# Softmax weights of 24 head groups split in natural layout and transposed by DMA, keys through one fp32 copy, and the natural context made by DMA transposes

### Which function is being tuned?

```python
# x (8,128,256), ctx (8,128,128), 16 heads of 128, MLP 2048
x = x + xattn(layernorm(x), ctx)        # q = h@Wq, k = c@Wk, v = c@Wv; q, k rms-normed per head
                                        # softmax(q k^T / sqrt(128)) v, then @ Wo
x = x + ffn(layernorm(x))               # 4-bit weights: out = (gelu(h@Wg) * (h@Wu)) @ Wd
```

### What was edited?

1. Weights of groups 6 to 29: ScalarE makes the high half of `pn` in natural layout (`p_nat`), VectorE the low half, and SyncE issues one DMA transpose of both into `pt_ring`; `mix` waits for its landing. Groups 0 to 5, 30 and 31 stay on PE. The factor S_P moves into the reciprocal sums, by one more 128x4 instruction per group on VectorE (`scale_sums`).
2. Keys of groups 6 to 31: VectorE writes all four normalised heads as fp32 (`kn_part`, twice as wide), ScalarE copies them to the high half, and VectorE subtracts for the low half. Before, two heads went straight from PSUM and two through the fp32 copy.
3. The natural context is no longer loaded and split; four DMA transposes turn the split halves of `ct`.
4. The second layernorm's normalisation moves from VectorE to GpSimd, and the order of the pieces is new on every engine, in the prologue and in the loop.

```diff
+        P_FROM, P_TO = 6, 30
+            def turn_ctx(n, a, b):
+                sp.wait_ge(lo_done["ct_b" if a else "ct_a"], 1)
+                src, dst = ((ct_hi, cx_hi), (ct_lo, cx_lo))[n]
+                sp.dma_start_transpose(dst[:, CD * a:CD * b].rearrange("p (b c) -> p b c", c=CD),
+                                       src[:, T * a:T * b]).then_inc(cx_in["cx_b" if a else "cx_a"], 16)
...
             load_wq(0)
+            turn_ctx(0, 0, 2)
             load_wq(1)
             load_wk(3)
+            load_x()
             load_wq(2)
-            load_x()
             load_wo(0)
             load_wv()
+            load_wq(3)
+            load_wo(1)
             load_ct(2, B)
-            load_wq(3)
-            load_cx(2, B)
-            load_wo(1)
-            load_cx(0, 2)
+            turn_ctx(0, 2, B)
+            turn_ctx(1, 2, B)
+            turn_ctx(1, 0, 2)
...
-                sp.wait_ge(k_part_lo, t + 1 - DMA_KEYS)
+                sp.wait_ge(k_dve_lo, t + 1 - DMA_KEYS)
...
+            def turn_weights(t):
+                sp.wait_ge(pn_lo, t + 1 - P_FROM)
+                sp.wait_ge(mixed, t - 1)
+                sp.dma_start_transpose(
+                    pt_ring[:, t % 2, :, :].rearrange("p w (h n) -> p (w h) n", h=HG),
+                    p_nat(t).rearrange("p w n -> p (w n)")).then_inc(p_landed[t % 2], 16)
...
             for t in range(DMA_KEYS, NS):
                 turn_keys(t)
+                if on_queue(t - 4):
+                    turn_weights(t - 4)
...
+            def weights_natural_high(t):
+                act.wait_ge(p_normed, t + 1)
+                wait_weights(act, t - 2)
+                nc.scalar.activation(p_nat(t)[:, 0, :], pn[:, t % 2, :], ACT.Copy).then_inc(pn_hi, 1)
...
-                act.wait_ge(kn_hi, t + 1 - DMA_KEYS)
-                nc.scalar.activation(k_nat(t)[:, 0, 256:512], k_full(t), ACT.Copy).then_inc(k_part_hi, 1)
...
-                for out_v, h in ((heads(k_nat(t)[:, 0, :])[:, 0:2, :], slice(0, 2)),
-                                 (k_full(t).rearrange("p (h n) -> p h n", h=2), slice(2, 4))):
-                    ins = nc.vector.tensor_tensor(out_v, heads(k_bank(t)[:, :])[:, h, :],
-                                                  k_rstd[:, t % 4, h].unsqueeze(2).broadcast_to([P, 2, D]), ALU.mult)
-                ins.then_inc(kn_hi, 1)
-
-            def keys_natural_low(t):
...
+                ins = nc.vector.tensor_tensor(heads(k_full(t)), heads(k_bank(t)[:, :]),
+                                              k_rstd[:, t % 4, :].unsqueeze(2).broadcast_to([P, HG, D]), ALU.mult)
                 ins.then_inc(k_normed, 1)
...
+                nc.vector.tensor_tensor(k_nat(t)[:, 1, 0:512], k_full(t)[:, 0:512], k_nat(t)[:, 0, 0:512],
+                                        ALU.subtract).then_inc(k_dve_lo, 1)
...
+            def scale_sums(t):
+                dve.wait_ge(exps, t + 1)
+                need(dve, p_normed, t - 3)
+                nc.vector.tensor_tensor(rden[:, t % 4, :], den[:, t % 4, :], p_inv[:, :], ALU.mult).then_inc(den_scaled, 1)
...
+            def weights_natural_low(t):
+                dve.wait_ge(pn_hi, t + 1 - P_FROM)
+                nc.vector.tensor_tensor(p_nat(t)[:, 1, :], pn[:, t % 2, :], p_nat(t)[:, 0, :],
+                                        ALU.subtract).then_inc(pn_lo, 1)
```

More of the change, by code:

```diff
@@ L146, in xattn_ffn @@
         x_in = [sem(f"x_in{i}") for i in range(2)]
-        W_NAMES = ("ct_a", "wk0", "wq0", "wk1", "wq1", "wk2", "wq2", "wk3", "wq3", "cx_a", "ct_b", "cx_b",
+        W_NAMES = ("ct_a", "wk0", "wq0", "wk1", "wq1", "wk2", "wq2", "wk3", "wq3", "ct_b",
                    "wv", "wo0", "wo1")
         w_in = {n: sem(f"{n}_in") for n in W_NAMES}
+        cx_in = {n: sem(f"{n}_in") for n in ("cx_a", "cx_b")}
         gains_in, codes_in = sem("gains_in"), sem("codes_in")
@@ L165, in xattn_ffn @@
         eps_set, kn_hi, k_part_hi, k_part_lo = (sem(n) for n in ("eps_set", "kn_hi", "k_part_hi", "k_part_lo"))
+        den_scaled = sem("den_scaled")
+        k_dve_lo, pn_hi, pn_lo = sem("k_dve_lo"), sem("pn_hi"), sem("pn_lo")
+        p_landed = [sem(f"p_landed{i}") for i in range(2)]
         k_landed = [sem(f"k_landed{i}") for i in range(2)]
@@ L228, in k_full, with p_nat, on_queue, on_tensor @@
             return kn_part[:, t % 2, :]
+        P_FROM, P_TO = 6, 30
+        def p_nat(t):
+            return p_parts[:, 1024 * (t % 2):1024 * (t % 2) + 1024].rearrange("p (w n) -> p w n", w=2)
+        def on_queue(t):
+            return P_FROM <= t < P_TO
+        def on_tensor(t):
+            return valid(t) and not on_queue(t)
+        def turned_before(t):
+            return min(t, P_FROM) + max(t - P_TO, 0)
+        def wait_weights(eng, t):
+            if on_queue(t):
+                eng.wait_ge(p_landed[t % 2], 16 * ((t - P_FROM) // 2 + 1))
+            else:
+                need(eng, pt_lo, turned_before(t + 1))
         def wait_turned(eng, t):
@@ L364, in _ @@
                 turn_keys(t)
+                if on_queue(t - 4):
+                    turn_weights(t - 4)
                 if t % 3 == 0 and t // 3 - 2 < CH:
                     load_scales(t // 3 - 2)
+            for t in range(NS - 4, P_TO):
+                turn_weights(t)
             out_v = out.rearrange("(b t) n -> t b n", t=T)
@@ L401, in normalise_weights @@
                 pool.wait_ge(rden_done, t + 1)
[L402 removed]
+                if on_queue(t - 2):
+                    pool.wait_ge(pn_lo, t - 1 - P_FROM)
+                else:
+                    need(pool, p_turned, turned_before(t - 1))
                 nc.gpsimd.tensor_tensor(
@@ L495, in _ @@
             normalise_weights(6)
+            normalise_weights(7)
             query_root(8)
             square_low(9)
[L498 to L501, removed]
             for s in range(LEAD, LAST):
+                if valid(s + 2):
+                    key_root(s + 2)
+                if batch_end(s - 7):
+                    ln2_norm_tile((s - 7) // NG)
+                for c, n, h in pieces_at(s + 2):
+                    weights(c, n, P * h, P * h + P)
+                if valid(s):
+                    query_root(s)
+                if batch_end(s - 6):
+                    ln2_root((s - 6) // NG)
                 if valid(s + 1):
                     square_low(s + 1)
[L505 to L514, removed]
+                if valid(s - 1):
+                    normalise_weights(s - 1)
             ln2_root(B - 1)
+            ln2_norm_tile(B - 1)
             for c in range(2, CH):
@@ L632, in _ @@
             ln_high(0)
+            split("wq1")
             square_keys(1)
-            split("wq1")
             split("wk3")
+            square_queries(0)
+            queries_high(0)
             square_keys(2)
-            square_queries(0)
             keys_high(0)
-            queries_high(0)
             split("wq2")
+            square_queries(1)
+            queries_high(1)
             square_keys(3)
             keys_high(1)
[L643 to L646, removed]
             m_high(0)
+            split("wq3")
             m_high(1)
             exponentials(0)
+            queries_high(2)
+            m_high(2)
             square_queries(2)
-            queries_high(2)
-            split("wq3")
-            m_high(2)
+            keys_high(2)
             square_keys(4)
+            split("ct_b")
+            m_high(3)
+            m_high(4)
             keys_high(3)
-            m_high(3)
             exponentials(1)
+            square_queries(3)
             queries_high(3)
+            m_high(5)
+            square_keys(5)
+            exponentials(2)
             weights_high(0)
-            square_queries(3)
-            m_high(4)
             ln_high(1)
-            square_keys(5)
-            m_high(5)
+            queries_high(4)
+            square_queries(4)
             keys_high(4)
-            exponentials(2)
-            square_queries(4)
-            queries_high(4)
             m_high(6)
+            ln_high(2)
+            m_high(7)
             square_keys(6)
-            ln_high(2)
-            split("cx_a")
-            m_high(7)
             weights_high(1)
@@ L676, in _ @@
             square_queries(5)
+            mix_high(0)
             queries_high(5)
-            mix_high(0)
+            keys_high(5)
+            ln_high(3)
             square_keys(7)
-            keys_high(5)
             keys_part_high(6)
-            ln_high(3)
             exponentials(4)
-            queries_high(6)
+            weights_high(2)
+            mix_high(1)
+            square_queries(6)
             keys_part_high(7)
-            square_queries(6)
-            weights_high(2)
             square_keys(8)
             ln_high(4)
-            mix_high(1)
+            queries_high(6)
+            mix_high(2)
+            weights_high(3)
             exponentials(5)
-            weights_high(3)
             square_queries(7)
@@ L695, in _ @@
             ln_high(5)
```

(246 more changed lines are left out.)

236 lines of the change are left out of this document (77 added, 159 removed).

### What did one profiled run look like?

How to read it: one execution, slowest core, us unless ns; L and a number is a source line. 1 busy time by engine, 2 the same in 40 slices (tenths; PEclk the granted TensorE clock), 3 DMA queues, 4 the chain that set the end, 5 groups by cost and what they waited for, 6 DMA issues and landing times.

```text
span 337.0 us, 8291 instructions
## 1 busy us (share of the span) xinstructions
PE 314.2 (93%) x2972; PEld 229.7 (68%) x2972; DVE 272.7 (81%) x630; ACT 222.2 (66%) x559; POOL 216.6 (64%) x219
## 2 busy tenths in 40 slices
PE   0878998989999999998899999999999999999995
PEld 0467876768888888887688966566665556665554
DVE  1999999999999999999999898983478557743353
ACT  3798998898999999998799985133424233323221
POOL 1499987888798988897879877566045807550000
PEclk9999999999999999999999999999999999999999
DMA  6993704231454333333333300000000000000011
GB/s 169 394 393 90 329 2 110 43 72 37 77 78 85 74 81 64 76 70 81 62 81 65 64 2 0 0 3 0 3 0 2 0 0 2 0 2 0 0 64 62
DMA packets 37415, 23.07 MB, mean 68 GB/s; under 512 B 29184, under 2 KB 34432, under 8 KB 37120
## 3 DMA queue, kind: packets, MB, share of 16 engines
q1 hardware_dynamic: 36816, 22.29, 25.7%
q10 hardware_dynamic: 560, 0.26, 0.3%
HBM read 14.68 MB, written 1.05 MB: 47 GB/s over the span
## 4 chain that ended last, share of the span: by engine, by line
PE 53%; DVE 25%; issue 9%; POOL 5%; ACT 4%; DMA 3%; ACTq 0%; DVEq 0%; POOLq 0%
PE bank L1203 17%; PE bank L1205 16%; PE bank L1204 16%; DVE q_ring L862 3%; DVE kss L870 3%; DVE u_ring L879 2%; DVE bank L840 2%; DVE kn L827 2%; DMA gains<-gk 2%; DVE kn_part L819 2%; PE bank L1251 2%; DVE kn L819 1%; DVE kn L834 1%; POOL ffn L442 1%; DMA k_ring<-kn 1%
## 5 line engine op out<-in xcount | busy, mean ns | idle before, releaser
L442 POOL TENSOR_TENSOR ffn<-stage,sc_hi 128x512 f16<-128x512 f16 (+1 forms) x30 | 32.3, 1097 | 38.5 <-DVE stage L940 38.5
L561 ACT ACTIVATE prob<-bank,neg_top,q_rstd 128x128 f32<-128x128 f32 x128 | 56.8, 463 | 0.1
L613 ACT ACTIVATE prob<-bank 128x512 f32<-128x512 f32 x32 | 19.1, 596 | 53.4 <-PE bank L1205 53.4
L962 DVE SCALAR_TENSOR_TENSOR bank<-bank,prob 128x512 f32<-128x512 f32 x32 | 22.3, 697 | 34.0 <-ACT prob L613 34.0
L1203 PE MATMUL bank<-xt_hi,ffn 128*128 128x512 f16 x128 | 48.5, 379 | 0.0
L1204 PE MATMUL bank<-xt_lo,ffn 128*128 128x512 f16 x128 | 48.5, 379 | 0.0
L1205 PE MATMUL bank<-xt_hi,ffn 128*128 128x512 f16 x128 | 48.5, 379 | 0.0
L1203 PE MATMUL bank<-xt_hi,wq_hi 128*128 128x128 f16 x256 | 44.7, 219 | 1.6 <-DVE wq_lo L794 0.8
L414 POOL TENSOR_TENSOR k_rstd<-kss,mhalf 128x4 f32<-128x4 f32 x32 | 32.6, 1020 | 20.1 <-DVE kss L870 19.8
L1204 PE MATMUL bank<-xt_lo,wq_hi 128*128 128x128 f16 x256 | 44.7, 219 | 0.0
L1205 PE MATMUL bank<-xt_hi,wq_lo 128*128 128x128 f16 x256 | 44.6, 219 | 0.0
(11 more groups left out here) (119 smaller groups left out, 987.5 us busy)
## 6 DMA issues: line engine op xcount, KB each, us to landing
stage<-packed SPq DMA_DIRECT2D x1, 3072.0 KB, 11.1
stage<-scales SPq DMA_DIRECT2D x64, 48.0 KB, 2.1
stage<-wq SPq DMA_DIRECT2D x4, 512.0 KB, 9.1
stage<-wo SPq DMA_DIRECT2D x2, 1024.0 KB, 11.8
stage<-wk SPq DMA_DIRECT2D x4, 256.0 KB, 5.8
stage<-wv_t SPq DMA_DIRECT2D x1, 1024.0 KB, 11.5
out<-x_sb SPq DMA_DIRECT2D x8, 128.0 KB, 1.8
x_sb<-x SPq DMA_DIRECT2D x1, 768.0 KB, 10.2
```

Source lines behind the costliest of these rows:

```text
L442: ins = nc.gpsimd.tensor_tensor(dst[:, :, k], mags[:, :, k], sc[:, k].unsqueeze(1).broadcast_to([P, 2, b - a]), ALU.mult)
L561: ins = nc.scalar.activation(prob[:, t % 2, h], S_BANK[t % 2][:, h], ACT.Exp, scale=q_rstd[:, t % 4, i:i + 1], bias=neg_top[:, t % 4, i:i ...
L613: nc.scalar.activation(prob[:, u % 2, :], bank[GATE[u % 2]][:, :], ACT.Gelu_apprx_tanh, scale=1.0 / (S_F * S_X)).then_inc(gelued, 1)
L962: nc.vector.scalar_tensor_tensor(out=up[:, :], in0=up[:, :], scalar=S_I / (S_F * S_X), in1=prob[:, u % 2, :], op0=ALU.mult, op1=ALU.mult). ...
```

### What were the times without the change?

| | |
|---|---|
| median of 3 runs | 337.15 us (336.55 to 337.99) |
| the profiled execution's own time | 338.87 us |
| its span | 337.0 us |
| TensorE granted clock | 0.999 |
| busy: PE / VectorE / ScalarE / GpSimd | 314.2 / 272.7 / 222.2 / 216.6 us |
| chain that ended last: PE / DVE / issue / POOL / ACT / DMA | 53 / 25 / 9 / 5 / 4 / 3% |

### What did the forecast say?

Attention was taken as bound by VectorE and ScalarE at about 5.2 us a group, GpSimd about 5.0; 24 x 0.2 = 5 us plus 1 us for context splits gave 337.1 - 6 = 331 us, predicted 331.5, range 324 to 337.5.

### Faster or slower?

Change in run time: +4.7%.

The changed kernel takes 354.35 us (351.38 to 357.25), the kernel before 337.3 us (336.55 to 337.99); the ratio is 1.0474, with a 95% interval of 1.0436 to 1.0513. The change costs 16 us by this ratio and 17 us by the medians: one of the four runs, the one of 357.25 us, was in a slower state and is left out of the ratio. The predicted range was 324 to 337.5 us.

What follows compares the result with a forecast made beforehand.

Steps and rivals of the forecast that it cites:

- the DMA side has room: DMA queue, attention stage: a key transpose lands 3.1 us after issue; even one after the other two nearly fit a group.
- strongest way to the slower side: Weights' chain shares one queue with the keys: each group waits 0.3 us, giving 339 us; chance of slower 0.13.
- VectorE's work per group was to fall by 0.25 us: VectorE, attention: two 512-wide key instructions replace five narrower ones; net 0.25 us saved, a group about 5.2 us.
- The three terms put down: VectorE per group: 0.25 us saved on keys, 0.05 us added scaling, second norm's tile (0.41 us in four groups) leaving.
- the prediction's own tenth of a microsecond of overlap: VectorE key work: listed durations overlap by about 0.1 us each, so 0.25 us saved was counted, not 0.5.
- The added scaling: VectorE, each group: a small scaling instruction is added, at 0.05 us.
- GpSimd was to go from 4.8 to about 5.0 us a group: GpSimd, attention: takes the second norm's tile from VectorE; time a group rises from 4.8 to about 5.0 us.
- ScalarE's key copy: ScalarE, attention: copy grows from 256 to 512 columns, 0.41 to 0.60 us, making 5.2 us a group.
- The period was to fall by 0.2 us: Attention stage: time per group falls from about 5.4 to about 5.2 us; 24 x 0.2 = 5 us.
- The 1 us put down for the context's splits: Natural context's splits, gone from both engines, add 1 us of gain.
- PE was to give back time by losing the weights' transposes: PE, attention: four fp32 transposes, 0.44 us on the chain, leave 24 groups; PE could give back 11 us in all.
- the predicted gain of 6 us: Whole kernel: 5 us from the shorter group period plus 1 us from the context's splits.

Runs made afterwards that it cites:

- repaired kernel: Changed kernel with the transpose of the weights issued ahead of the key transpose in SyncE's loop: 338.82 us, ratio 1.0020 to the kernel before.

### Why was the prediction wrong: the queue was counted by its load, not by its order?

The prediction was 331.5 us, 6 us faster, with a chance of 0.13 on slower; measured were 354.35 us, 17 us slower by the medians and 16 us by the ratio.

**The main cause: the transpose of the weights stands in SyncE's in-order queue behind work that isn't ready or isn't urgent.** With the single edit that issues the weights' transpose ahead of the key transpose in the loop, the kernel took 338.8 us, 1.002 of the time before; that gives back 15 of the 16 us lost. Merging the eight small scale loads that held the same queue for 3.8 to 5.3 us in every third group gave 342.4 us by itself. PE's waits for the landing of the weights in the attention stage were 18.7 us in the changed kernel, 2.6 us with the weights first. In one traced group the weights were ready at 194.5 us and issued at 197.7 us, since the key transpose ahead of them waited for VectorE's remainder and then took 1.2 us to issue. The two edits together were not run.

The step that failed was "the DMA side has room: a key transpose lands 3.1 us after its issue, and even one after the other two nearly fit a group". The landing time was right (3.2 us measured), and the DMA engines had room. What was missing is the time from ready data to issue. The keys are turned about two groups ahead of their use and could wait; the weights are used one step of the pipeline later and could not. The prediction did name the right chain as its strongest way to the slower side, with 339 us; it put 0.3 us on each of 24 groups beyond the predicted period, where the loss on the same base was about 0.9 us (16.5 us more between the first key transpose and the gated layer than before, and the 6 us of gain that did not come). It left out that PE computes the next group's query sums only after the mix, so each stall delays the next group's softmax too.

**VectorE's work per group was to fall by 0.25 us**: it did not. (The three terms put down, 0.25 us less, 0.05 us more and 0.1 us less, add to 0.30.) The 512-wide product of the keys took the 0.68 us that were put down. The 512-wide remainder of the keys, which reads both operands from SBUF, took 1.0 us on average. Together they are 1.69 us as listed, against 1.92 us before; after the prediction's own tenth of a microsecond of overlap for each of the three instructions fewer, nothing is left. The added scaling is 0.19 us as listed, 0.09 us after the same overlap, where 0.05 us was put down. The remainder overlaps GpSimd's 512-wide work, and both lengthen: GpSimd's product of the weights went from 1.07 to 1.42 us, though nothing in it changed. With the weights first in the queue they were 1.39 and 0.99 us; with the key remainder then moved to another place on VectorE, they fell to 1.04 and 0.77 us, so the overlap is shown to be the cause of the lengths. Removing it brought no time back: that kernel took 341.5 us, more than the 338.8 us without the move, since the later remainder holds the key transposes, and what stands behind them, longer in SyncE's queue. The Trainium skill has this rule, SBUF — State Buffer, "Who interferes with whom": a VectorE instruction with two SBUF inputs contends with a GpSimd instruction that reads SBUF, and the order of issue decides which one is blocked. The trace agrees on the contention: in the changed kernel a remainder that began at 175.21 us and overlapped the product took 1.34 us and the product 1.48 us; in the next group they did not overlap and took 0.66 and 1.03 us.

**GpSimd was to go from 4.8 to about 5.0 us a group**: too small. Before, it was busy 68.6 of the 80 us from 100 to 180 us. The second norm's tile costs 1.27 us on GpSimd, where VectorE needed 0.41 us, so 0.32 us a group, and the product above 0.35 us. With the weights first, GpSimd was busy 19.6 to 19.9 of 20 us in four of the five stretches from 100 to 200 us, and some 70% of the chain of waits ran through it. ScalarE's key copy took 0.63 us, near the 0.60 us put down, and ScalarE was never full there (15.8 to 19.0 of 20 us).

**The period was to fall by 0.2 us, to about 5.2 us, set by ScalarE and VectorE with GpSimd just below**: this is where the expected gain went even with the queue in order. From the row maximum of group 10 to that of group 31 a group took 5.34 us before, 6.27 us in the changed kernel and 5.75 us with the weights first (in an execution 3 us above that kernel's median). The repaired kernel equals the kernel before largely because it enters this stretch ahead, with the row maximum of group 10 at 80.1 in place of 84.3 us. GpSimd alone does not set the time either: with the second norm's tile back on VectorE as well the time stayed at 338.9 us (1.0035, 1.0014 to 1.0056), a group took 5.50 us, and VectorE was busy 19.9 to 20.0 of 20 us from 100 to 180 us. Each edit that relieved GpSimd loaded VectorE or the queue, so that the two engines together hold the repaired kernel back is argued and not isolated. The 1 us put down for the context's splits was not measured by itself.

**PE was to give back time by losing the weights' transposes**: right in kind. With all weights transposed by PE and everything else as changed the kernel took 344.9 us, 1.8% or 6 us more than with DMA transposes issued in time. The 6 us are an upper bound for what the weights' move is worth, since about 3 us of them lie in groups 7 to 10, where the kernel with the weights on PE stalled for 2.4 us in an order not made for it. That it equals the predicted gain of 6 us is chance, because that gain was built of other terms. The rest of the change, in this order, costs up to 7 us (344.9 against 338.1 us), where a gain had been put down. How those 7 us divide among the context, the new order and the contention was not tried; putting the old keys back alone, with the queue still blocked, gave 355.0 us and does not tell.

### What carries over to other kernels?

When a transfer joins a queue that an engine serves in program order, write down for each entry when its data are ready and when its result is needed; a full queue and a badly ordered one look different only in the time between the end of the producer and the issue. The entry with the least slack goes first, and bulk loads with plenty of slack go in few DMAs (here one held the queue for 0.6 us, eight for 3.8 us or more). When an instruction is moved to SBUF operands or to GpSimd, cost it by what the other of VectorE and GpSimd does at that moment, not by its mean in the old place.

### What did the runs show of the hardware that was not expected?

Eight small DMAs of 48 KB issued back to back held SyncE for 3.8 to 5.3 us in the changed kernel, mostly 0.42 us each, with single ones up to 1.9 us; one DMA of the same 384 KB held it for 0.62 to 0.65 us. A DMA transpose of 128x1024 fp16 held it for 1.23 to 1.28 us in most cases and landed 3.0 to 4.9 us after its issue started.

With the stalls went a lower clock. The changed kernel's granted clock was 0.91 in the stretches 140 to 160, 180 to 200 and 200 to 220 us, where it was 1.00 before. After PE had waited 2.48 us, its 256-wide matmuls were twice as far apart. Timeline of PE, changed kernel, two matmuls of an undisturbed set, then two of the disturbed one:

```profile
181.94 0.27 PE L1243 MATMUL bank<-m_hi,u_ring 128*128 128x256 f16 x1
182.05 0.27 PE L1244 MATMUL bank<-m_lo,u_ring 128*128 128x256 f16 x1
...
189.71 0.42 PE L1243 MATMUL bank<-m_hi,u_ring 128*128 128x256 f16 x1
189.93 0.42 PE L1244 MATMUL bank<-m_lo,u_ring 128*128 128x256 f16 x1
```

The distance is 0.11 us in the first pair and 0.22 us in the second, the levels of 2.4 and 1.2 GHz. From the mix to the end of project_out PE took 3.5 us there (188.75 to 192.27) in place of 2.0 us (181.28 to 183.25). A mean of 0.91 over 20 us is 3.6 us at the lower level, in which 1.8 us of work are lost; three such stretches make an estimate of 5 us of PE time, part of the 16 us. Its share was not isolated. Waits do not always cost clock: the kernel with merged scale loads still waited 12 us for the weights in its profiled execution and kept a clock of 1.00. Nor does the loss need the lower clock: with the old keys put back alone, one execution took 353.6 us at a clock of 1.00.
